# Loading the constants of all later stages during the first attention, and writing a two-layer loop out

**Profiler page.** One profiled execution on the slowest core, in us unless ns is written; L12 is line 12 of the kernel. 1 busy time (PEld: TensorE's weight loads), 2 busy tenths in 40 slices (PEclk: granted clock), 3 DMA queues, 4 the chain that ended last, 5 costly groups with the idle time before them and its releaser, 6 DMA issues. The chain is left out here.

```text
span 2739.1 us, 55070 instructions
## 1 busy us (share of the span) xinstructions
PE 2255.2 (82%) x17268; PEld 1001.4 (37%) x17268; DVE 1653.4 (60%) x2416; ACT 1429.9 (52%) x2876; POOL 728.5 (27%) x878
## 2 busy tenths in 40 slices
PE   4369888888888699977599996673379999999995
PEld 2112222222222376754367773441243222222224
DVE  5479888888885477745477754443025555555542
ACT  1227777777777367752276662251124444444442
POOL 2100000000000578742387861101300101010125
PEclk8669999999999799998899998896688999999998
DMA  4511010101010222222222212286240111111113
GB/s 130 160 47 31 30 39 20 39 20 39 20 39 1 67 53 51 53 49 73 75 50 52 54 43 68 76 224 177 91 113 24 47 33 36 46 46 41 28 34 84
DMA packets 202870, 164.72 MB, mean 60 GB/s; under 512 B 55610, under 2 KB 173300, under 8 KB 202484
## 3 DMA queue, kind: packets, MB, share of 16 engines
q1 hardware_dynamic: 193944, 153.34, 20.7%
q10 hardware_dynamic: 6748, 5.69, 0.8%
q0 software_dynamic: 2048, 4.20, 0.6%
HBM read 90.92 MB, written 54.53 MB: 53 GB/s over the span
## 5 line engine op out<-in xcount | busy, mean ns | idle before, releaser
L417 DVE TENSOR_REDUCE arena<-banks 128x1 f32<-128x1024 f32 x512 | 606.5, 1220 | 87.8 <-PE banks L290 75.2
L387 ACT ACTIVATE arena<-banks 128x512 f32<-128x512 f32 x1024 | 535.8, 603 | 198.2 <-PE banks L316 197.9
L778 DVE TENSOR_REDUCE arena<-banks 128x1 f32<-128x1024 f32 x256 | 312.9, 1224 | 284.3 <-PE banks L640 284.3
L755 ACT ACTIVATE arena<-banks 128x512 f32<-128x512 f32 x512 | 278.0, 595 | 355.2 <-PE banks L676 355.2
L290 PE MATMUL banks<-arena 48*128 48x512 bf16 x1024 | 341.4, 399 | 64.2 <-DMA arena<-qk 37.4
L316 PE MATMUL banks<-arena 51*128 51x512 bf16 x1024 | 318.0, 387 | 57.8 <-ACT arena L387 56.0
L640 PE MATMUL banks<-arena 32*128 32x512 f32 x1024 | 297.2, 670 | 14.1 <-DMA arena<-qk 12.2
L669 PE MATMUL banks<-arena 32*128 32x512 f32 x1024 | 300.6, 647 | 0.0
L686 PE MATMUL banks<-arena 128*64 128x512 f32 x1024 | 276.6, 619 | 0.0
L326 PE MATMUL banks<-arena 128*32 128x512 f32 x2048 | 276.3, 612 | 0.1
L316 PEld LDWEIGHTS banks<-arena 51*128 51x128 bf16 x1024 | 77.6, 94 | 376.4 <-ACT arena L387 344.4
(11 more groups left out here) (218 smaller groups left out, 3431.9 us busy)
## 6 DMA issues: line engine op xcount, KB each, us to landing
arena<-arena SPq DMA_DIRECT2D x128, 132.0 KB, 2.3
v<-arena SPq DMA_DIRECT2D x64, 256.0 KB, 3.3
arena<-v SPq DMA_DIRECT2D x32, 512.0 KB
arena<-qk SPq DMA_DIRECT2D x62, 256.0 KB
qk<-arena SPq DMA_DIRECT2D x64, 128.0 KB, 2.4
stream<-arena SPq DMA_DIRECT2D x24, 256.0 KB, 2.3
arena<-qk SPq DMA_DIRECT2D x62, 96.0 KB
arena<-in_L_attn_x SPq DMA_DIRECT2D x16, 256.0 KB, 3.6
```

Of the source, the lines that this page charges most:

```text
L387: nc.scalar.activation(probs[:, n % RING, :], stbank(n), ACT.Exp, scale=scale)\
L417: nc.vector.tensor_reduce(rowmax[half][:, at:at + 1], wide(n), AX.X, ALU.max).then_inc(s_jobdone, 1)
L755: nc.scalar.activation(probs[:, n % RING, :], stbank(n), ACT.Exp, scale=scale).then_inc(s_exp, 1)
L778: nc.vector.tensor_reduce(rowmax[half][:, h, t:t + 1], wide(n), AX.X, ALU.max).then_inc(s_jobdone, 1)
```

**Old kernel.**

| | before |
|---|---|
| time, median of 3 | 2752.72 us (2749.09 to 2753.55) |
| profiled execution | 2740.82 us, span 2739.1 us |
| PE busy | 2255.2 us (82%) |
| DVE busy | 1653.4 us (60%) |
| ACT busy | 1429.9 us (52%) |
| POOL busy | 728.5 us (27%) |
| DMA moved | 164.72 MB, mean 60 GB/s |

**Computes.**

```python
# L0 attn: 16 heads of 8, all pairs of 1024 positions
scores = einsum('bhsd,bhtd->bhst', rope(q), rope(k)) * SCALE
out = einsum('bhst,bhtd->bhsd', softmax(scores), v) @ w_out.T + b_out
# L0 ffn: DEPTH = 2 layers of
h = shift_token(x); q, k, v = split(h @ wqkv)
q, k = rotary_xpos(l2norm(q) * qs, l2norm(k) * ksc)      # tables of position x 64
sim = where(mask, -big, einsum(8.0 * q, look_around(k)))
x = x + (softmax(sim) @ look_around(v)) @ wo
h = layernorm(shift_token(x)) * lg + lb
a, g = split(h @ w1 + b1)
x = x + (a * gelu(g)) @ w2 + b2
# L1 attn and experts: q = x Wq, latent = x Wkv_down, k, v = latent Wk_up, Wv_up; logits = x W_sw + b_sw
```

**Modification.** A class `Constants` holds the weights, tables and masks of all stages behind the first attention in SBUF. SyncE issues all their loads in split_attention, behind the rows of unit 0 and ahead of the loads of unit 1. GpSimd prepares the tables of both layers and the masks there, once its second share of unit 0 is done. The loads, waits and preparations in local_attention, feed_forward, middle_phase, final_phase and the block of four tables are gone. The loop over the two layers is a Python loop, so that the code of both layers stands in the program. In the enter stage ScalarE's pieces of a turn come in another order: the store comes last and the root before first_part.

```diff
@@ split_attention, GpSimd
             negate(1, 1, job_base(0) + next(n for _, n, k, w in plan(True, False) if (k, w) == ("max", WIDE - 1)) + 1)
+            pool.wait_ge(s_parts, 2)
+            constants.prepare(pool)
             with pool.Fori(0, UNITS - 1) as v:
@@ split_attention, SyncE
             rows(0, 0, HT + 2 + 1)
+            constants.load(sp)
             sp.wait_ge(s_cleared_later, 1)
             unit(0, 0, True)
...
             sp.wait_ge(s_rows[1][1], 16 * ROWS * (UNITS // 2))
+            constants.loaded(sp)
@@ enter_phase, ScalarE
-            chunk_turns(act, ((1, values_copy), (2, stream_copy), (0, store_second), (1, first_part), (3, root), (1, second_part)))
+            chunk_turns(act, ((1, values_copy), (2, stream_copy), (3, root), (1, first_part), (1, second_part), (0, store_second)))
@@ local_attention
-    wq = arena.f32(3, INNER)
-    wo_sb = arena.f32(PAIRS, D)
-    scales = arena.f32(2, 2, DH)
-    tabs = arena.f32(2, TB, 2, DH)
-    mask_f = arena.f32(2, 2 * SPAN)
-    mask = arena.bf16(2, PAIRS, P)
+    wq, wo_sb = constants.wqkv[:, layer], constants.wo[:, layer]
+    tabs, mask = constants.tables[layer], constants.mask
...
-            sp.dma_start(wq, wqkv[bass.ds(layer, 1), :, :].rearrange("a p (w n) -> (a p) w n", w=3)).then_inc(s["w"], 16)
-            sp.dma_start(wo_sb, wo[bass.ds(layer, 1), :, :].rearrange("a (c p) n -> (a p) c n", p=P)).then_inc(s["w"], 16)
-            sp.dma_start(scales, q_scales[bass.ds(layer, 1), :, :, :, :].rearrange("a p x w d -> (a p) x w d"))\
-                .then_inc(s["w"], 16)
-            sp.dma_start(tabs, tables).then_inc(s["w"], 16)
-            sp.dma_start(mask_f, masks).then_inc(s["w"], 16)
...
-            pe.wait_ge(s["w"], WEIGHTS)
             pe.wait_ge(s["clear"], CLEARED)
-            pe.wait_ge(s["tab"], 5)
...
-            dve.wait_ge(s["w"], WEIGHTS)
-            nc.vector.tensor_scalar(scales[:, :, 0, :], scales[:, :, 0, :], 8.0, None, ALU.mult).then_inc(s["tab"], 1)
-            dve.wait_ge(s["tab"], 1)
-            for x in range(2):
-                nc.vector.tensor_tensor(tabs[:, x], tabs[:, x],
-                                        scales[:, x].unsqueeze(1).broadcast_to([P, TB, 2, DH]), ALU.mult)\
-                    .then_inc(s["tab"], 1)
-            for w in range(2):
-                rows = slice(DH * w, DH * (w + 1))
-                nc.vector.tensor_copy(mask[rows], mask_f[rows, :, DH * w:DH * w + P].unsqueeze(2).broadcast_to(
-                    [DH, 2, PAIRS, P])).then_inc(s["tab"], 1)
-            dve.wait_ge(s["tab"], 5)
@@ feed_forward (w1_sb, w2_sb, b1_sb, b2_sb, ln_sb are now slices of constants)
-            pool.wait_ge(s["w"], 16 * LOADS)
...
-            act.dma_start(w1_sb, w1[bass.ds(layer, 1), :, :].rearrange("a p (w n) -> (a p) w n", w=2)).then_inc(s["w"], 16)
-            for k in range(BLOCKS):
-                act.dma_start(w2_sb[0:size[k], k, :], w2[bass.ds(layer, 1), HB * k:HB * k + size[k], :].rearrange(
-                    "a r n -> (a r) n")).then_inc(s["w"], 16)
-            act.dma_start(b1_sb[0:HB], b1[bass.ds(layer, 1), :, :, :].rearrange("a r w k -> (a r) w k")).then_inc(s["w"], 16)
-            act.dma_start(b2_sb, b2[bass.ds(layer, 1), :, :].rearrange("a p n -> (a p) n")).then_inc(s["w"], 16)
-            act.dma_start(ln_sb, ln[bass.ds(layer, 1), :, :].rearrange("a p n -> (a p) n")).then_inc(s["w"], 16)
-            act.wait_ge(s["w"], 16 * LOADS)
...
-            dve.wait_ge(s["w"], 16 * LOADS)
+class Constants:
...
+    def load(self, sp):
+
+        t = self.t
+        for dst, src in ((self.raw, t["xpos"]), (self.mask_f, t["masks"]),
+                         (self.scales, t["qk_scales"].rearrange("l p x w d -> p l x w d"))):
+            sp.dma_start(dst, src).then_inc(self.s_tables, 16)
+        for dst, src in ((self.wqkv, t["wqkv"].rearrange("l p (w n) -> p l w n", w=3)),
+                         (self.wo, t["wo"].rearrange("l (c p) n -> p l c n", p=P)),
+                         (self.w1, t["w1"].rearrange("l p (w n) -> p l w n", w=2)),
+                         *((self.w2[0:self.size[k], :, k, :], t["w2"][:, HB * k:HB * k + self.size[k], :].rearrange("l r n -> r l n"))
+                           for k in range(BLOCKS)),
+                         (self.b1[0:HB], t["b1"].rearrange("l r w k -> r l w k")),
+                         (self.b2, t["b2"].rearrange("l p n -> p l n")),
+                         (self.ln, t["ln_gb"].rearrange("l p n -> p l n")),
+                         (self.w_out, t["w_out"]), (self.b_out, t["b_out"]),
+                         (self.wq, t["l1_wq"].rearrange("p (c n) -> p c n", c=2)), (self.wkd, t["l1_wkd"]),
+                         (self.wku[0:64], t["l1_wku"].rearrange("p (c n) -> p c n", c=2)), (self.wvu[0:64], t["l1_wvu"]),
+                         (self.wsw, t["l1_wsw"]), (self.bsw, t["l1_bsw"]),
+                         (self.wo1, t["l1_wo"].rearrange("(c p) n -> p c n", p=P)), (self.iota8, t["iota8"]),
+                         (self.token, t["token"]), (self.first_k, t["first_k"]), (self.ones, t["ones"])):
+            sp.dma_start(dst, src).then_inc(self.s_weights, 16)
...
+    def prepare(self, pool):
+
+        n = 0
+        for piece, value in ((self.wku[64:P], 0.0), (self.wvu[64:P], 0.0), (self.eights, 8.0)):
+            n += 1
+            self.nc.gpsimd.memset(piece, value).then_inc(self.s_ready, 1)
+            pool.wait_ge(self.s_ready, n)
+        pool.wait_ge(self.s_tables, 48)
+        n += 1
+        self.nc.gpsimd.tensor_tensor(self.scales[:, :, :, 0, :], self.scales[:, :, :, 0, :],
+                                     self.eights.unsqueeze(1).broadcast_to([P, 2, 2, DH]), ALU.mult).then_inc(self.s_ready, 1)
+        pool.wait_ge(self.s_ready, n)
+        for layer in range(2):
+            for x in range(2):
+                n += 1
+                self.nc.gpsimd.tensor_tensor(self.tables[layer][:, x], self.raw[:, x],
+                                             self.scales[:, layer, x].unsqueeze(1).broadcast_to([P, TB, 2, DH]), ALU.mult)\
+                    .then_inc(self.s_ready, 1)
+                pool.wait_ge(self.s_ready, n)
+        for w in range(2):
+            n += 1
+            rows = slice(DH * w, DH * (w + 1))
+            self.nc.gpsimd.tensor_copy(self.mask[rows], self.mask_f[rows, :, DH * w:DH * w + P].unsqueeze(2).broadcast_to(
+                [DH, 2, HEADS // 2, P])).then_inc(self.s_ready, 1)
+            pool.wait_ge(self.s_ready, n)
@@ middle_phase (weights from constants)
-            for piece, value in ((vrow, 0.0), (vrow[:, :, :, 32:33], 1.0), (wku_sb, 0.0), (wvu_sb, 0.0), (lat, 0.0)):
+            for piece, value in ((lat, 0.0), (vrow, 0.0), (vrow[:, :, :, 32:33], 1.0)):
...
-            pe.wait_ge(s["w"], 16 * LOADS)
-            pe.wait_ge(s["clear"], 5)
...
-            for dst, src in ((w_out_sb, w_out), (b_out_sb, b_out), (wq_sb, wq.rearrange("p (c n) -> p c n", c=2)),
-                             (wkd_sb, wkd), (wsw_sb, wsw), (bsw_sb, bsw)):
-                act.dma_start(dst, src).then_inc(s["w"], 16)
-            act.wait_ge(s["clear"], 5)
-            act.dma_start(wku_sb[0:LR], wku.rearrange("p (c n) -> p c n", c=2)).then_inc(s["w"], 16)
-            act.dma_start(wvu_sb[0:LR], wvu).then_inc(s["w"], 16)
+            act.wait_ge(s["clear"], 3)
@@ final_phase: wo_sb = constants.wo1, its load and TensorE's wait for it are gone
@@ build
-            with nc.Fori(0, 2) as layer:
-                phase(local_attention, identf, identb, layer, stream, mid, t["wqkv"], t["qk_scales"], t["wo"],
-                                t["xpos"], t["masks"])
-                phase(feed_forward, identf, layer, mid, stream, t["ln_gb"], t["w1"], t["b1"], t["w2"],
-                             t["b2"])
+        for layer in range(2):
+            phase(local_attention, identf, identb, layer, stream, mid, constants)
+            phase(feed_forward, identf, layer, mid, stream, constants)
...
-            with nc.Block() as block:
-                @block.sync
-                def _(sp):
-                    for dst, name in ((iota8, "iota8"), (token, "token"), (first_k, "first_k"), (ones, "ones")):
-                        sp.dma_start(dst, t[name]).then_inc(s_cst, 16)
-                    sp.wait_ge(s_cst, 64)
```

More of the change, by code:

```diff
@@ L89, with split_attention @@
 PAIR_OF_ONES = float(np.array([0x3F803F80], np.uint32).view(np.float32)[0])
-def split_attention(nc, sem, arena, bank, identb, identf, qk_rows, v_rows, out_rows):
+def split_attention(nc, sem, arena, bank, identb, identf, qk_rows, v_rows, out_rows, constants):
     name, heads, hd = "A", 4, 8
@@ L1119, with local_attention @@
 NEG = -1e30
-def local_attention(nc, sem, arena, bank, identf, identb, layer, stream, mid, wqkv, q_scales, wo, tables, masks):
+def local_attention(nc, sem, arena, bank, identf, identb, layer, stream, mid, constants):
     mark = arena.at
@@ L1159, in local_attention @@
     ot = arena.f32(PAIRS, P)
-    s = {n: sem("l_" + n) for n in (
```

(94 more changed lines are left out.)

**After the run.** New time over old: 0.9837, so faster.

| | before | after |
|---|---|---|
| time, median | 2750.9 us (4 runs, 2744.19 to 2753.55) | 2704.92 us (4 runs, 2703.03 to 2707.2) |
| ratio | | 0.9837, 95% interval 0.9817 to 0.9857 |
| profiled execution | 2740.82 us, span 2739.1 us | 2705.6 us, span 2703.8 us |

The kernel is 46 us faster by these medians, 1.6%. In later runs the kernel before had medians of 2745.4 us (7 runs), 2744.57 us (13) and 2746.27 us (10), so that some 5 of the 46 us belong to the first four runs of before. Its profiled execution is one of its quickest, so that the two traces are only 35 us apart. A second trace of before, at 2747.12 us, stands beside it in the table of stages. Each stage is taken from its first instruction in the timeline to that of the next; "middle" has the block of four tables in it.

The account below looks back on a forecast made before the run. Where the change acts, the kernel was taken as bound by stage starts, engines standing until weights landed and were prepared. Gains of 44 at starts, minus 13, plus 12, made 43 us: 2710 us forecast, range 2690 to 2738.

Parts of the forecast that it names:

- Starts of stages: At stage barriers engines wait for weights to land and be prepared; removing this gives 11.5 us per local attention, 44 overall.
- the feed-forward: Its norm, released by the last small weight, was expected to begin about 6 us earlier, twice, so 12 us.
- the middle stage and the removed block: The middle stage should give 4 us and the removed block of four tables 4 us.
- The price in the first attention: Constants queued ahead of unit 1 on SyncE make it land near 204 instead of 187: about 13 us lost, once.
- The enter stage: With ScalarE's store last, first_part and the norm start earlier: 2 us for each of six turns, 12 in all.
- the constant layer index: In the two layers' code, counted together with the final stage as a gain of about 1 us.

**Why the prediction was right, and which steps of it missed.**

The prediction was 2710 us for a measured 2704.92 us: 44 us won at the starts of stages, 13 us paid in the first attention, 12 us won in the enter stage.

**The main cause.** The kernel is 46 us faster because five stages no longer begin with a wait for their own constants, and because the enter stage turns faster, by more than the first attention loses. Between the two profiled executions (2740.82 and 2705.6 us) the two local attentions gain 12.5 and 12.7 us, the two feed-forwards 4.0 and 6.6, and the middle stage with the removed block 8.0: 43.8 us in all, and the enter stage 12.0. The first attention loses 20.3. That makes 35.5 us (from times not rounded), and the two spans differ by 35.3. Against a second trace of the kernel before, taken at 2747 us, which is nearer to its median, the same stages come to 38.9 us and the whole span to 41.5. With everything of the change but the new order in the enter stage, the kernel took 2718.12 us against 2744.57, 26 us less; these are the constants and the written-out layers together. No run has the constants loaded ahead with the loop kept, so their share in the time is read from the stages of the traces and not from a run of its own.

**Starts of stages: right in place, and near in size.** The prediction read from the trace that TensorE stood until VectorE had prepared the tables, and put the gain at 11.5 us for each local attention; they gave 12.5 and 12.7. In the first of them TensorE's first matrix product came 14.35 us behind the first load of the stage and comes 2.4 us behind it now. With the layers written out and the loads left in place, the local attentions took 330.2 and 331.8 us, as before, so this gain is that of the loads and the preparation. For the feed-forward it said 6 us each; they gave 4.0 and 6.6, since the shifted rows that the first norm needs take 4.9 and 3.1 us themselves. For the middle stage and the removed block it said 8 us; they gave 8.0.

**The price in the first attention: mis-sized, 20.3 us instead of 13.** SyncE issues the constants ahead of the loads of unit 1, the second of the 16 units of this stage. The term that failed let two things run at once: 22 us to move 5.5 MB, and 16 us to issue the loads. It had unit 1 land 17 us later (at 204 instead of 187 us), which is about the issuing alone; with its own 22 us of moving the loss would have been 18 us. Measured, the delay is a sum. SyncE got through the issue of the tenth load, the first bias, only 18.3 us after it began the first load (184.3 less 166.0), and then needed 8.3 us more for the fifteen small loads behind it, so that the loads of unit 1 were issued 26.6 us later than they would have been, 9.6 us more than the 17. TensorE asked for unit 1 at 181.3 us, which on the clock of before, 12.0 us later, is 193.3 instead of the predicted 191; that takes 2.3 us off. SyncE was held not only while the large loads filled the DMA engines (to 178 us), but until 184.3, when about one of the 16 was still at work (share 0.07 from 183 to 184); what holds it over these last microseconds stays open. That the place in the queue is the cause, and not the bytes or GpSimd's work beside VectorE, is shown by the kernel with the same loads and the same preparation but with unit 1's loads in front: the wait is gone, the first attention takes 750.9 us instead of 775.2, and the kernel 2681.02 us, 23.9 us less than the kernel after, and 22.4 less than the one with only the bias laid out otherwise, which was measured beside it (2703.43). That the short runs of the bias are not the cause is shown by the bias laid out in one run per partition: its issue still took 7.05 us and the wait 20.4 us.

The Trainium skill, "DMA: Bandwidth & Descriptors", section "Issuing engines are not separate DMA queues", says that the sequencer's time to start a DMA is usually small beside the DMA itself. This stretch of the trace is a case that differs: SyncE's issues of the fifteen small loads at the end took 8.3 us while the DMA engines were busy for about half of the time (0.53 and 0.38 in the stretches from 186 to 194 us).

**The enter stage: the size right by luck, the reason wrong.** In this stage ScalarE takes, in each turn, the square root of the norm (root), the copy that makes the first bf16 part (first_part) and the issue of its stores. The prediction took the gain of 12 us from the store being issued last, since ScalarE spent 4.50 us on issuing it ahead of first_part. Putting the store last adds nothing to what the root gains. In the kernel before, the root alone, moved ahead of first_part with the store left where it was, brought the enter stage from 137.9 to 125.6 us and the time from 2745.4 to 2731.05 us. With both moved it took 125.9 us. The kernel after with the old order took 2718.12 us, 13.2 more. What held the turn was a cycle over three engines: first_part waited for SyncE's store of an older chunk to land, SyncE issued that store only behind the store of the newly normed chunk, and the norm waited for the root, which stood behind first_part on ScalarE. The row of first_part named a DMA store as what ended its wait; the prediction put the wait down to ScalarE issuing its own, which had ended 2.7 us before first_part started, while SyncE's store still had to land. The store moved by itself, with the root left behind first_part, was not run.

**The layers written out: mis-sized.** The prediction gave the constant layer index, together with the final stage, 1 us. Written out alone, with every load left in place, the kernel took 2731.82 us against 2745.4, a ratio of 0.9944 (0.9927 to 0.996), while before against itself gave 1.0001 (0.9983 to 1.0018). The local attentions did not change (330.2 and 331.8 us). Of the 10 us between its profiled execution (2737.14 us) and the second trace of before (2747.12 us), 6.2 lie in the first attention (748.5 against 754.7 us), whose code the edit does not touch. Of these, 2 us are seen in every trace: one half unit in four took 22.13 us in all three traces of kernels with the loop, and 21.85 us in all five with the layers written out. Some 4.5 are two pairs of half units of about 47.3 us instead of 45.1, which stand in this trace of before and not in that of the layers written out; but such pairs stand in the trace of the kernel after too, and with the loop kept and only the root moved there are none and the first attention took 751.5 us. So they are not shown to come from the loop. Why the half units differ, and where the rest of the 13.6 us comes from, stays open. In the kernel after the 2 us are hidden by the price: the first half unit ends 88.2 us into the stage instead of 65.9, which is 22.4 us later by times not rounded, and the stage as a whole is 20.3 us longer.

**That the sum came out within 5 us is in part luck.** The price was larger by 7 us, which alone would make 2717 us of the forecast. Against it stand the writing out, which was worth 13.6 us by itself where it had been given at most 1, and the kernel before, whose median was 2752.7 us when the forecast was made and about 2745 in later runs.

**What to carry to other kernels.**

Loads that are hoisted into an earlier stage still stand in somebody's queue: put them behind the next loads that the running stage needs, and count the time until the large ones let the queue go and the time to issue the small ones as a sum (18.3 and 8.3 us here). Where an engine in a software pipeline waits for a store, follow whose store it is and what that engine must see first; a short piece that stands behind the wait can close a cycle over three engines, and here moving the root, 0.2 us long, gave the 12 us that the 4.50 us of issue beside it had been thought to cost. A hoist pays at each stage start about as far as the data of that stage are ready earlier than its constants were, which the timeline of the start shows: the first norm of the two feed-forwards starts 4.8 and 6.9 us earlier in its stage, and the stages gained 4.0 and 6.6.

**What the runs showed of the hardware.**

SyncE's issue of one small load took 7.05 us behind some 4.8 MB of large loads, with short runs and without them, and less than 0.95 us in another place of the queue; from 183 to 184 us, shortly before that issue ended at 184.3, only about one of the 16 DMA engines was at work (share 0.07). For 4 us (170 to 174) the loads into SBUF ran at 413 GB/s. The Trainium skill, "DMA: Bandwidth & Descriptors", section "Where 436 GB/s comes from", puts the ceiling of the SBUF ports at 435 GB/s, with which the trace agrees, and that of HBM for one core at about 358 GB/s, half of the 716 GB/s of a stack that two cores share. With one core at work the trace exceeds the latter in this stretch; the measurement decides. And where a loop over two stages was written out, one half unit in four of another stage, which lies ahead of the loop, took 21.85 us in five traces, instead of 22.13 in the three with the loop, without a cause that the traces show.
